# Row scales of quantised weights: a scalar-tensor-tensor op on two units at a time in place of a tensor-scalar op on one

**Profiler page.** One profiled execution on the slowest core, in us unless ns is written; L12 is line 12 of the kernel. 1 busy time (PEld: TensorE's weight loads), 2 busy tenths in 40 slices (PEclk: granted clock), 3 DMA queues, 4 the chain that ended last, 5 costly groups with the idle time before them and its releaser, 6 DMA issues.

```text
span 218.6 us, 3702 instructions; the slowest of 8 cores (213.4 to 218.6 us)
## 1 busy us (share of the span) xinstructions
PE 169.0 (77%) x1426; PEld 124.3 (57%) x1426; DVE 179.1 (82%) x270; ACT 118.1 (54%) x180; POOL 115.0 (53%) x99
## 2 busy tenths in 40 slices
PE   0570968299697989992699988985996554999994
PEld 0220935057444544461589876874884544888884
DVE  0759469999999899998998796899998799997434
ACT  2141344764345591048867979329988470229750
POOL 0014492049793599944388878636662075256200
PEclk9997699959969999899589999999999585699999
DMA  5999977561570875009977999649602477001021
GB/s 115 273 271 313 292 240 181 177 253 36 174 270 3 189 292 193 0 6 322 324 279 241 315 303 302 260 155 363 259 0 64 196 218 298 0 9 45 27 73 50
DMA packets 9473, 40.34 MB, mean 185 GB/s; under 512 B 1394, under 2 KB 3826, under 8 KB 5744
## 3 DMA queue, kind: packets, MB, share of 16 engines
q1 hardware_dynamic: 9456, 40.11, 56.8%
HBM read 37.49 MB, written 1.05 MB: 176 GB/s over the span
## 4 chain that ended last, share of the span: by engine, by line
DVE 39%; PE 28%; DMA 16%; issue 6%; SPq 5%; ACT 3%; POOL 2%; DVEq 0%; ACTq 0%
PE work L1274 11%; DVE am L762 11%; DMA raw<-in_wgu 11%; PE work L1244 7%; DMA raw<-in_wgu_last 5%; PE slots L1129 4%; DVE ws L779 3%; DVE region L998 2%; DVE region L873 2%; DVE region L1044 2%; PE work L1177 2%; PE slots L1122 2%; DVE region L1050 1%; DVE region L845 1%; DVE M L840 1%
## 5 line engine op out<-in xcount | busy, mean ns | idle before, releaser
L762 DVE TENSOR_REDUCE am<-raw 128x2 f32<-128x2048 f32 (+2 forms) x28 | 67.1, 2396 | 11.0 <-DMA raw<-in_wgu 8.1
L501 POOL TENSOR_SCALAR raw<-raw,rw 128x1024 f32<-128x1024 f32 x43 | 47.7, 1122 | 35.5 <-DVE rw L785 35.5
L584 ACT ACTIVATE wT<-slots 128x1024 bf16<-128x1024 f16 x43 | 41.0, 1036 | 13.7 <-PE slots L1122 13.7
L1244 PE MATMUL work<-region,wT 128*128 128x256 bf16 (+1 forms) x352 | 40.8, 274 | 0.0
L1244 PEld LDWEIGHTS work<-region,wT 128*128 128x128 bf16 (+1 forms) x352 | 34.3, 99 | 4.0 <-issue 0.2
L1122 PE MATMUL slots<-ident,raw 128*128 128x128 f16 x344 | 24.9, 227 | 8.0 <-ACT ident L669 5.1
L1274 PE MATMUL work<-region 128*128 128x128 bf16 x352 | 26.6, 235 | 5.3 <-DVE region L1050 5.3
L1122 PEld LDWEIGHTS slots<-ident,raw 128*128 128x128 f16 x344 | 21.9, 102 | 14.3 <-DMA const<-in_const 5.9
L1274 PEld LDWEIGHTS work<-region 128*128 128x128 bf16 x352 | 22.9, 105 | 8.8 <-DVE region L1050 5.7
L584 ACT ACTIVATE region<-slots 128x1024 bf16<-128x1024 f16 (+1 forms) x26 | 23.0, 955 | 8.1 <-PE slots L1129 8.1
L622 ACT ACTIVATE region<-work 128x512 f32<-128x512 f32 x22 | 12.9, 596 | 21.2 <-PE work L1136 16.1
(11 more groups left out here) (113 smaller groups left out, 253.0 us busy)
## 6 DMA issues: line engine op xcount, KB each, us to landing
raw<-in_wgu SPq DMA_DIRECT2D x21, 1024.0 KB, 9.4
raw<-in_wd SPq DMA_DIRECT2D x6, 1376.0 KB, 7.8
region<-in_wd SPq DMA_DIRECT2D x2, 1376.0 KB, 10.1
region<-in_ctx SPq DMA_DIRECT2D x2, 512.0 KB, 11.1
xl<-in_x SPq DMA_DIRECT2D x4, 256.0 KB, 6.7
region<-region SPq DMA_DIRECT2D x4, 256.0 KB, 6.0
out<-xl SPq DMA_DIRECT2D x7, 128.0 KB, 1.8
region<-in_w_rms SPq DMA_DIRECT2D x1, 512.0 KB, 6.3
```

What stands on the lines that cost most here:

```text
L501: pool.tensor_scalar(raw_gu(u)[:, g, :], raw_gu(u)[:, g, :], rw[:, u, g:g + 1], LOW_MAGIC, ALU.mult, ALU.add).then_inc(rounded_by_pool, 1)
L584: act.activation(out_ap, src, ACT.Copy, bias=-HALF_MAGIC).then_inc(slot_free, 1)
L762: dve.tensor_reduce(am[:, u, 0:n], src, AX_X, ALU.max, apply_absolute_value=True).then_inc(row_max_done, 1)
L1244: mm = pe.matmul(bank[0:n, g * L:(g + 1) * L], w, qT[:, k, :], start=(k == 0), stop=(k == NK - 1))
```

**Starting point.**

| | us |
|---|---|
| time, median of 3 runs | 224.67 (224.11 to 225.30) |
| span of the profiled execution, slowest core | 218.6 |
| spans of the 8 cores | 213.4 to 218.6 |
| DVE busy | 179.1 (82%) |
| PE busy | 169.0 (77%) |
| ACT busy | 118.1 (54%) |
| POOL busy | 115.0 (53%) |
| DVE, row maxima (`am`), 28 ops | 67.1 |
| DVE, row scales (`ws`), 30 ops | 10.2 |
| POOL, rounding of gate and up blocks (`raw`), 43 ops | 47.7 |

**Reference program.**

```python
def _quant_w(W):
    ws = jnp.max(jnp.abs(W), axis=1, keepdims=True) / QMAX      # QMAX = 127
    ws = jnp.maximum(ws, 1e-08)
    Wq = jnp.clip(jnp.round(W / ws), -QMAX, QMAX)
    return (Wq, ws)
...
x = x + tanh(g_xattn[0]) * autocorrelation_attention(layernorm(x), ctx, ctx)
# feed-forward on h = layernorm(x), with RMS norm and int8-style rounding of tokens (q, s):
gate = jnp.einsum('td,id->ti', q, Wgq) * s * wsg.T              # Wg, Wu: 2752 x 1024
up = jnp.einsum('td,id->ti', q, Wuq) * s * wsu.T
h = jax.nn.silu(gate) * up
q2, s2 = _quant_act(h)
out = jnp.einsum('ti,di->td', q2, Wdq) * s2 * wsd.T             # Wd: 1024 x 2752
x = x + tanh(g_ffn[0]) * out
```

**Modification.** The scales of a unit were one tensor-scalar op (times 1/127, then the maximum with 1e-8). They become a scalar-tensor-tensor op that takes the 1e-8 from a tile of constants, filled once at the start. In five of the calls, which cover units 1 to 15, DVE now takes the maxima of two units and then makes one op for the scales of both and one for their inverses; unit 11 stays alone. The units from 16 on are still taken one at a time.

```diff
+        floors = sb("floors", [P, 2, 2])
...
+        floors_done = sem("floors_done")
...
                 dve.wait_ge(row_max_done, end)
-                dve.tensor_scalar(ws[:, u:end, 0:n], am[:, u:end, 0:n], 1.0 / QMAX, 1e-8, ALU.mult,
-                                  ALU.max).then_inc(row_scale_done, end - u)
+                dve.scalar_tensor_tensor(out=ws[:, u:end, 0:n], in0=am[:, u:end, 0:n], scalar=1.0 / QMAX,
+                                         in1=floors[:, 0:end - u, 0:n], op0=ALU.mult,
+                                         op1=ALU.max).then_inc(row_scale_done, end - u)
...
+                    assert last <= NI - 1 or u >= NI - 1
...
+            dve.memset(floors[:, :, :], 1e-8).then_inc(floors_done, 1)
+            dve.wait_ge(floors_done, 1)
             dve.wait_ge(ctx_in[0], 16)
...
             weights(1)
             products(0)
-            weights(3)
+            weights(3, 2)
             correlations(0)
             largest(0)
             keep(0)
             products(1)
-            weights(7)
+            weights(7, 2)
             weighted(0)
             correlations(1)
             largest(1)
             keep(1)
             residual(0, 0)
-            weights(9)
+            weights(9, 2)
             weighted(1)
             residual(0, 1)
-            weights(12)
+            weights(12, 2)
...
-            weights(Q_AFTER + GU_SLOTS)
+            weights(Q_AFTER + GU_SLOTS, 2)
```

**Estimate beforehand.** Bounds: DVE's list up to 104 us, behind it the loop of load, maxima, rounding and transposition. Terms -1.5 + 1.7 + 2.7 + 0.4 = +3.3 us gave 227.9 us, range 224.6 to 230.4.

**Outcome.** The edit cost 2.3% of the run time.

The changed kernel took 229.35 us (median of 6 runs, 227.91 to 231.83) against 224.99 us for the kernel before beside it (6 runs, 221.90 to 226.98): 4.4 us more. The ratio is 1.0234, 95% interval 1.0127 to 1.0341. It is slower; whether by more than 2% that interval leaves open.

A forecast was written before the change was run, and what follows sets the result against it.

The forecast's parts named there:

- Main cause: Units 12 and 13: POOL can start unit 12 only at about 110.0 instead of 107.29, +2.7 us, passed on to PE.
- The op itself wins nothing: Scale op on DVE: the scalar-tensor-tensor kind waits for POOL too, so the op itself should win little.
- The strongest way to a faster kernel: New op does not wait for POOL, some 4 us off DVE's path: about 222.5 us; chance of faster 0.14.
- one of the same kind that had taken 1.16 us instead of 0.41: Scalar-tensor-tensor at 66.77 us, two SBUF inputs, ended just after POOL's roundings at 67.67: this kind waits too.
- +1.7 us, as POOL's products move onto those of DVE: Units 3 and 4: POOL starts some 2.3 us later, its products move about 1.9 us onto DVE's: +1.7 us.
- two of the merges (0.8 us): Merged scale ops and inverses on DVE: 0.38 us a pair with gaps, about four pairs on its path, -1.5 us.
- the prediction's terms (-1.5 and +1.7): DVE's path: -1.5 us from about four merged pairs; units 3 and 4: +1.7 us from POOL's later products.
- a later arrival of unit 13: Pair of units 12 and 13: attention ends later, so unit 13 arrives later, adding some 0.4 us of wait.
- 3.1 for units 12 and 13: Units 12 and 13: +2.7 us from POOL's later start on unit 12, +0.4 us from unit 13's later arrival.

The follow-up runs named there:

- the first four experiments: Against the kernel before (224.68 us): new op, no pairs 225.32; pairs in units 1 to 10 only 228.14; pairs 12/13 and 14/15 229.58; pair 12/13 only 229.71 us.

**Why the prediction was right, and where its sizes were off.**

The prediction was slower, 227.9 us, 3.2 us above the time before; the measured change is 4.4 us, to 229.35 us, within its range of 224.6 to 230.4.

**Main cause, right.** The main cause of the 4.4 us is the order of DVE's work on units 12 and 13. The change lets DVE take the maxima of units 12 and 13 before it makes the scales of unit 12, and PE, done with the attention, has nothing to do until unit 12 is rounded. With only this order changed, and not one op merged, the kernel took 229.27 us against 225.84; with only these two units paired 229.71 against 224.68 (ratio 1.0123, 1.0013 to 1.0233); with units 13 and 14 paired instead 225.90 against 225.84. POOL begins unit 12 at 2.9 us after the last small op of the token scales before and at 5.2 to 8.3 us in the changed kernel. The prediction put this at 2.7 us; where the load of unit 13 is there in time, the traces show 2.3 for POOL and 2.5 for the first feed-forward matmul (8.4 us behind that small op instead of 5.9). By the metric the pairs of the attention alone cost as much as this order alone, 3.5 against 3.4 us; the mean spans of the cores set the two apart. The order costs +3.3 ± 0.9 us at the higher clock and +3.1 ± 0.5 at the lower, the pairs of the attention -0.1 ± 0.9 and +2.6 ± 0.5. So the order is the main cause on all cores, and on those near 0.82 the pairs of the attention are a second one.

**The op itself wins nothing, right.** The strongest way to a faster kernel was an op that does not wait for POOL. The prediction argued against it that the scalar-tensor-tensor op would wait for POOL as the tensor-scalar op did, from one of the same kind that had taken 1.16 us instead of 0.41. The new scale op took 2.40 us at its longest (2.17 with no pairs, 2.18 for the old op), where most take 0.16, and the long one began at 50.30 us and ended at 52.70, about halfway through POOL's two products of 50.32 to 54.98 us. With the new op and no pairs the kernel took 225.32 us against 224.68, and its mean core spans differ by +0.4 ± 0.6 us at the higher clock and +0.6 ± 0.4 at the lower. The Trainium skill, "SBUF — State Buffer", section "Who interferes with whom", says that a DVE instruction with two SBUF inputs contends with a GpSimd instruction that reads SBUF, and that issue order decides which of the two is blocked. By that rule the new op is no way around the wait, and these traces agree that it waits, with 2.17 and 2.40 us; which of the two was issued first they do not show, as the starts lie 0.02 us apart.

**The pairs of the attention: right for DVE, wrong for the kernel.** For the stretch in which units 3 to 6 are prepared the prediction had +1.7 us, as POOL's products move onto those of DVE, less two of the merges (0.8 us): 0.9 net. The traces show 19.0 us instead of 17.5: +1.5, and DVE's two products took 4.17 us instead of 2.36. From the second products of DVE to the last small op of the token scales it is 1.1 us shorter (21.0 instead of 22.1 us): two ops are merged away, and two scale ops wait for POOL (0.88 and 0.79 us) where three did (0.83, 0.87 and 0.87 us). Together that is +0.4 us by the time the token scales are made, close to the +0.2 of the prediction's terms (-1.5 and +1.7). But with these pairs alone the kernel took 228.14 us against 224.68. The cores near a clock of 0.9 lost nothing (-0.1 ± 0.9 us); those near 0.82 lost 2.6 ± 0.5. The prediction followed DVE's list and left out that DVE then runs ahead of PE: on the cores near 0.82 PE begins to transpose the tokens 2.1 to 2.8 us after the small op instead of 1.4, three of six cores wait 1.1 to 1.8 us for unit 12's load, and the first feed-forward matmul comes 7.2 us after the small op instead of 6.0.

**The step that was mis-sized: waits for loads.** The prediction gave 0.4 us for a later arrival of unit 13. The two cores of the changed kernel near a clock of 0.9 waited 0.0 and 0.4 us for it: from the last small op to the first feed-forward matmul 5.9 us before, 8.6 after. On the six cores near 0.82 that stretch went from 6.0 us (new op, no pairs) to 10.1. Of these 4.1 us, 2.5 are the reduction with what goes with it, 1.0 is the wait for the load of unit 13, and 0.6 a wait for the load of unit 12, for which the prediction had no term (two cores waited 1.5 and 1.7 us, the others 0.2 or less). The load of unit 12 begins only when PE has ended the attention's matmuls and transposed unit 8. A later end of the attention is not the only source of the wait for unit 13: with only the order of units 12 and 13 changed, the cores waited 0 to 1.4 us for it.

**A step that was missing: PE's clock.** The prediction passed the delay of unit 12 on to the matmuls at face value. But on core 6 the first 32 feed-forward matmuls took 5.32 us instead of 3.66. In both kernels the granted clock of that core is 0.50, the 1.2 GHz level, from 100 to 104 us, where PE has just waited 6 us for ACT. Before the change it is back at 0.79 from 104 to 108 and at 1.00 from 108 to 112 us; with the change, PE idle for another 2.04 us in front of unit 12, it is 0.50 and 0.53. With units 13 and 14 paired instead, and so without that idle time, the core took 3.66 us again. With only units 12 and 13 paired the four cores at the higher mean clock took 4.24, 5.32, 4.46 and 5.43 us, against 3.66 to 4.12 on the eight cores of the kernel before. Core 6 is not the rule, though: with the new op and no pairs two cores at the higher mean clock took 4.45 and 4.46 us with no such idle time. Over the cores near 0.9 of all profiled kernels, the eight in which unit 12 was held back average 4.95 us, the fourteen in which it was not, 3.90: about 1 us. Unit 13's transposition, and with it the next load, comes behind these matmuls, so this is added to the delay at that place. How much of it is left at the end was not measured by itself.

**The total is closer than its parts.** The prediction had +0.2 us for the pairs of the attention and 3.1 for units 12 and 13. Measured alone by the metric they cost 3.5 and 5.0 us, and the whole change 4.4. That the total came out within 1.5 us of the forecast is in part luck.

What stays open: why the two parts, each so costly alone, do not add up; where 1.0 of the 2.6 us goes that the pairs of the attention cost the cores near 0.82; and whether the pair of units 14 and 15 costs anything of its own. The two pairs together took 229.58 us, the first alone 229.71, while the mean core spans differ by 0.7 to 1.0 us with an error as large.

**What to carry to other kernels.**

Merging two small ops of a pipeline (here 14 ops gone, 1.1 us of DVE's busy time) delays the first of the two units by the whole work on the second, here a 2.3 us reduction, and possibly by its load. Look for the one place where the consumer stands ready and waits, and never merge there; one unit later the same merge cost nothing measurable (225.90 against 225.84 us). A shorter list for one engine is not yet a shorter kernel: with only the pairs of the attention, ten ops fewer, it took 228.14 us against 224.68. If an op is long only because it waits for another engine, look in the trace for an op of the new kind at a moment when that engine works, before changing to it.

**What the runs showed of the hardware.**

A short wait of PE at the lower clock cost more than its length. With 2.04 us of idle time between the token scales and unit 12's transposes, 32 matmuls took 5.32 instead of 3.66 us on core 6, at a mean granted clock of 0.52 instead of 0.95 over 105 to 112 us (0.50 is the 1.2 GHz level, 1.00 the 2.4 GHz level). Over all profiled cores with a mean clock near 0.9 the 32 matmuls averaged 4.95 us with such a wait and 3.90 without.

None of the 23 inverses of the changed kernel (one input each) took over 0.18 us on any core, while the scale ops just ahead of them took up to 2.40 us beside POOL, on as few as 128 x 4 values.

The lower clock of about 0.82 came over cores 0 and 1, 2 and 3, and so on, mostly two by two: in one run of the changed kernel the clocks were 0.832, 0.833, 0.828, 0.839, 0.916, 0.915, 0.818, 0.823, with spans of 226.9, 225.4, 228.4, 227.6, 222.9, 221.0, 229.9 and 229.1 us. Cores of the kernel before, on the chip of the first four experiments, were 2.8 us longer at the lower clock (217.4 against 220.2 us, 104 core spans), those of the changed kernel 4.5 us (221.4 against 225.9, 48 core spans).
